# First context scores between the last early value pieces, output bias per batch, one load moved

### Which function is being tuned?

```python
q = (layernorm(x) @ wq.T)   # 8 x 100 x 256, split into 16 heads
k = (ctx @ wk.T)            # 8 x 361 x 256
v = (ctx @ wv.T)
attn = softmax(q @ k.T / 4) # per batch and head: 100 x 361
x = x + tanh(g) * ((attn @ v) @ wo.T + bo)
...
```

### What was edited?

The first two scores are issued among the last early pieces: score 0 behind piece 17 of 0 to 19, score 1 behind piece 18. The wait for all four last pieces is split: piece 17 (bank 7) before score 2, the others before the first shifted scores. The bias is added by batch, in the third quad of each batch. The queries of batch 1 are loaded ahead of the second half of its keys.

```diff
+SCORES_AFTER = {len(EARLY) - 3: [0], len(EARLY) - 2: [1]}
...
             load_k(1, 0)
-            load_k(1, 1)
             sp.wait_ge(s("c_qst0"), 128)
             load_q(1)
+            load_k(1, 1)
...
-            link(nc.vector.tensor_tensor(x[:], x[:], grow[:].unsqueeze(1).to_broadcast([T, NB, D]), ALU.add))
+
+            def add_output_bias(b):
+                link(nc.vector.tensor_tensor(x[:, b, :], x[:, b, :], grow[:], ALU.add))
...
                     row_max(t + AHEAD, range(2, 4))
+                if g == 2:
+                    add_output_bias(b)
...
                     early(n)
+                    for m in SCORES_AFTER.get(n, ()):
+                        scores(m)
                     n += 1
...
             pe.wait_ge(s("c_vones"), 2)
-            for piece in EARLY[-len(KV_BANKS):]:
-                pe.wait_ge(s(read_out(piece)[0]), read_out(piece)[1])
             pe.wait_ge(s("q_low"), 2 * KT)
+            early_read(len(EARLY) - 3)
...
-            for n in range(4 * AHEAD):
+            for n in range(2, 4 * AHEAD):
                 scores(n)
+            for m in (len(EARLY) - 4, len(EARLY) - 2, len(EARLY) - 1):
+                early_read(m)
```

More of the change, by code:

```diff
@@ L1992, in _ @@
                         last.then_inc(s("o_pe"), 1)
[L1994 to L2005, removed]
-            for piece in EARLY[-len(KV_BANKS):]:
-                pe.wait_ge(s(read_out(piece)[0]), read_out(piece)[1])
-            pe.wait_ge(s("q_low"), 2 * KT)
             def scores(n):
@@ L2019, in scores, with early_read @@
                    True, True).then_inc(s("c_s"), 1)
+            n = len(FIRST)
+            for half in range(3):
+                for _ in BEFORE[half][n if half == 0 else 0:]:
+                    if half and EARLY[n] == BEFORE[half][BETWEEN]:
+                        c_queries(half - 1)
+                    if EARLY[n] == KS[BACK[1][0]][0]:
+                        pe.wait_ge(s("ld_ctx1"), 48)
+                    early(n)
+                    for m in SCORES_AFTER.get(n, ()):
+                        scores(m)
+                    n += 1
+                if half < 2:
+                    ln_pe("c", range(NB // 4 * half, NB // 4 * (half + 1)))
+            def early_read(n):
+                pe.wait_ge(s(read_out(EARLY[n])[0]), read_out(EARLY[n])[1])
+            pe.wait_ge(s("c_vones"), 2)
+            pe.wait_ge(s("q_low"), 2 * KT)
+            early_read(len(EARLY) - 3)
             def self_scores(n):
```

### What did one profiled run look like?

The page is one execution under the profiler, slowest core; times in us unless marked ns, Lnnn a source line. Parts: engine busy times, 40 slices in busy tenths (PEclk is TensorE's granted clock), DMA queues, the critical chain, the costliest instruction groups (busy, mean ns, idle before and its releaser), DMA issues.

```text
span 510.5 us, 9060 instructions
## 1 busy us (share of the span) xinstructions
PE 477.6 (94%) x3274; PEld 322.0 (63%) x3274; DVE 263.6 (52%) x656; ACT 193.4 (38%) x483; POOL 146.6 (29%) x177
## 2 busy tenths in 40 slices
PE   8999898999999989999999998799899899999991
PEld 7477654445557668888888876677667574444440
DVE  4746552122134686566669886786642226124351
ACT  2333131111113445555565666889841122100000
POOL 2320114010117125423336333330010775002142
PEclk9999889999999989999999999999998999999997
DMA  7999904579974686974623544368440254011100
GB/s 243 418 316 417 401 32 117 185 301 381 406 272 132 207 251 197 278 242 153 202 93 123 163 133 118 131 195 288 148 191 0 79 163 121 1 56 37 30 17 20
DMA packets 33829, 92.61 MB, mean 181 GB/s; under 512 B 7949, under 2 KB 19149, under 8 KB 30584
## 3 DMA queue, kind: packets, MB, share of 16 engines
q1 hardware_dynamic: 27576, 79.82, 45.4%
q0 software_dynamic: 5776, 12.13, 7.7%
q10 hardware_dynamic: 432, 0.07, 0.1%
HBM read 73.91 MB, written 18.43 MB: 181 GB/s over the span
## 4 chain that ended last, share of the span: by engine, by line
PE 77%; DVE 10%; issue 4%; ACT 3%; DMA 2%; POOL 2%; POOLq 0%; SPq 0%; DVEq 0%; ACTq 0%
PE pb L1634 71%; DVE nmx L1440 1%; POOL xs_dram L679 1%; DVE prob L1447 1%; PE pb L1849 1%; DVE nmx L1384 1%; DMA hN<-yt_dram 1%; PE pb L1644 1%; DVE hN L1158 1%; DVE x L1327 1%; PE pb L1958 1%; PE pb L1813 1%; PE pb L2091 1%; DMA xs_dram<-arena,slot 1%; DVE ctxbuf L1400 1%
## 5 line engine op out<-in xcount | busy, mean ns | idle before, releaser
L1634 PE MATMUL pb<-split 128*100 128x362 f32 (+3 forms) x352 | 84.5, 323 | 2.5 <-DVE nmx L1384 1.6
L1634 PE MATMUL pb<-ring,big 128*116 (+1 forms) x232 | 76.8, 578 | 0.0
L1384 DVE TENSOR_REDUCE nmx<-pb 100x1 f32<-100x361 f32 x128 | 62.2, 526 | 24.1 <-PE pb L1634 22.6
L1634 PEld LDWEIGHTS pb<-split 128*100 128x100 f32 (+2 forms) x352 | 59.8, 179 | 10.9 <-DVE nmx L1384 4.4
L1634 PEld LDWEIGHTS pb<-ring,big 128*116 128x116 f32 (+1 forms) x232 | 31.2, 162 | 42.0 <-issue 40.9
L1022 ACT ACTIVATE big<-pb 121x400 f32<-121x400 f32 (+1 forms) x96 | 48.2, 505 | 18.7 <-PE pb L1634 16.0
L740 POOL TENSOR_TENSOR shift<-consts,nmx 100x400 fp32r<-100x400 f32 x32 | 28.3, 885 | 70.5 <-DVE nmx L1384 67.3
L1634 PE MATMUL pb<-hT,wgu 128*128 128x400 f32 (+1 forms) x112 | 36.4, 464 | 3.2 <-ACT tT L955 1.3
L1634 PE MATMUL pb<-shift 100*121 100x400 f32 (+1 forms) x96 | 34.7, 361 | 0.0
L659 POOL TENSOR_TENSOR rstd<-std,minus_half 100x2 f32<-100x2 f32 (+2 forms) x13 | 11.8, 905 | 69.8 <-DVE std L1476 36.8
L1634 PE MATMUL pb<-wdn,big 128*100 128x256 f32 x128 | 29.2, 380 | 1.3 <-DVE big L1513 1.3
(11 more groups left out here) (277 smaller groups left out, 839.1 us busy)
## 6 DMA issues: line engine op xcount, KB each, us to landing
ring<-in_e_gate_up SPq DMA_DIRECT2D x12, 1024.0 KB, 9.8
split<-kx_dram SPq DMA_DIRECT2D x16, 724.0 KB, 5.1
ring<-in_e_down SPq DMA_DIRECT2D x12, 512.0 KB, 6.8
kx_dram<-split POOLq DMA_DIRECT2D x16, 362.0 KB, 4.5
ctxbuf<-in_e_gate_up SPq DMA_DIRECT2D x4, 1024.0 KB, 13.1
ring<-in_w_experts SPq DMA_DIRECT2D x4, 1024.0 KB, 8.3
ctxbuf<-in_ctxT SPq DMA_DIRECT2D x5, 726.0 KB, 11.3
split<-qx_dram SPq DMA_DIRECT2D x32, 100.0 KB, 2.5
```

Of the source, the lines that this page charges most:

```text
L1384: nc.vector.tensor_reduce(nmx[:, t % 4, q:q + 1], PB[SB[n % 3]][0:T, 0:CTX], AX.X, ALU.max, negate=True) \
L1634: return nc.tensor.matmul(o, l, r, start=start, stop=stop)
```

### How long did it take before?

| what | value |
|---|---|
| time, median of 3 | 509.9 us (508.43 to 510.93) |
| profiled execution: own time, span | 512.28 us, 510.5 us |
| TensorE matmul busy | 477.6 us (94%) |
| VectorE busy | 263.6 us (52%) |
| ScalarE busy | 193.4 us (38%) |
| GpSimd busy | 146.6 us (29%) |
| chain that ended last | TensorE 77%, VectorE 10%, issue 4%, ScalarE 3%, DMA 2%, GpSimd 2% |
| mean granted TensorE clock | 0.98 |

### Faster or slower?

The kernel now needs 0.63% more time.

| | before | after |
|---|---|---|
| time, median of 12 runs each | 510.77 us (507.74 to 512.13) | 513.35 us (509.5 to 516.05) |
| ratio | | 1.0063, 95% interval 1.0037 to 1.0088 |
| profiled execution: own time, span | 512.28 us, 510.5 us | 515.01 us, 513.2 us |

The change made the kernel slower by 0.6%; 508.5 us was forecast, between 506.3 and 510.4.

A forecast was written before the change was run, and what follows sets the result against it. Behind the start TensorE was taken to set the pace, with VectorE waiting for it; 509.9 us less 1.4 us for the earlier start gave 508.5 us, between 506.3 and 510.4.

The forecast's parts named there:

- The early start: Passage from early pieces to attention: first two scores among the last pieces bring maxima, first diagonal and shifted scores 1.4 us earlier.
- so the 1.4 us should stay until the end: Attention behind the start: TensorE sets the pace, so the whole 1.4 us won at the start remains in the final time.
- 1.6 us of TensorE waiting for maxima: From 174 to 300 us: TensorE waits only 1.6 us for maxima, VectorE 22.2 us for TensorE.
- no wait for these queries shows: Query loads of batch 1: the profile before shows no wait for them, so loading them sooner should gain nothing.
- The moved load should gain nothing: Queries of batch 1 loaded ahead of its second key half: no gain claimed from this order.
- Two quads of room: Second key half of batch 1, now loaded later: it has two quads more in which to land.
- The additions: Eight at 0.3 to 0.45 us in VectorE's idle time; rival: delays of 3.2 us, 511.7 us; slower by over 0.5%: 0.06.

### Why was the prediction wrong?

**Main cause.** TensorE reaches the first score of batch 1 before that batch's queries have landed. In the changed kernel it idles there for 3.35 us (188.59 to 191.94 us, the last load landing at 191.9), and the half clock behind it costs 2.3 us more: from that score to the second group of weighted values the kernel takes 12.72 us, where the kernel before takes 10.38. With these queries stored and loaded with batch 0's, and nothing else changed but the place of the neighbouring transfers, the wait and the half clock were gone and the kernel took 510.83 us: a ratio to the kernel before of 0.9993 (0.9962 to 1.0023), against 1.0063 (1.0037 to 1.0088) for the change as it was made. The granted clock of the runs goes the same way: 0.985 in the mean of the 12 runs of the changed kernel, 0.990 in 35 runs of the kernel before, 0.989 with the queries early. It is not the whole loss: with all scores put back behind the last piece, and so without this wait, the kernel still took 1.0045 (1.0011 to 1.0079) of the kernel before.

**The early start was sized rightly.** The prediction said that first diagonal and first shifted scores come 1.4 us earlier. The first diagonal came 1.53 us earlier. Without its wait the first score of batch 1 would have come 9.99 us (188.59 - 178.60) after the first of the last value pieces; it came at 11.36 us in a kernel with only the additions moved: 1.37 us.

**The step that failed: "so the 1.4 us should stay until the end".** The prediction took the start to be 1.4 us earlier and everything behind it to follow. It took from a total over 126 us, 1.6 us of TensorE waiting for maxima, that nothing else sets the pace, and from "no wait for these queries shows" that they had time to spare. A total of waits says nothing of a transfer that lands just in time. The queries of batch 1 landed at 191.9 us in the kernel before and were wanted at 192.24: 0.3 us of spare time, which the timeline would have shown beside the issue of these loads (185.47 to 187.95). In the kernel with only the additions moved it was 0.1 us: landed at 187.2 + 4.1 = 191.3 us, wanted at 191.40. Their issue is held by the landing of their own store in DRAM, not by TensorE: the last store was issued at 180.7 us and landed 4.7 us later before, at 179.6 and 4.5 after. Counted from a common mark, the start of the last value pieces (180.15 us before, 178.60 after), the first is issued at 5.32 us before (185.47 - 180.15) and at 5.48 after (184.08 - 178.60). A start 1.4 us earlier had to overtake them. The last load lands 11.75 us from the mark before and 13.30 after.

**The overtaken loads also became slower.** The maxima came earlier, and with them the stores of the next keys that GpSimd issues behind the second diagonal: at 188.77 us before, when the query loads had all been issued (187.95); at 185.69 after, among them. One of the four issues then took 1.51 us where the others took 0.55 to 0.63, and the last load landed 5.0 us after its issue in place of 4.5. No run took the stores away alone, but four traces side by side fit them: the last load took 3.6 us from issue to landing with all scores put back (neither the second key half nor a key store issued ahead of it), 4.5 in the kernel before (the key half), 5.0 in the changed kernel (the stores) and 6.3 with the loads in the old order (both). Of the 3.35 us of waiting about 1.8 come from the score being wanted earlier (12.09 - 9.99 = 2.10 us from the mark, less the 0.3 of spare time), and 1.55 from the loads landing later. The Trainium skill says, on the page "DMA: Bandwidth & Descriptors", section "Issuing engines are not separate DMA queues", that transfers issued from different engines run on the same 16 DMA engines and interleave. The traces agree: in the changed kernel with another 724 KB of keys issued ahead of them, the last of these loads took 6.3 us in place of 5.0.

**"The moved load should gain nothing"** (the queries of batch 1 loaded ahead of the second half of its keys) fits neither trace that bears on it. With the early start it helps there: with the loads put back in the old order TensorE idles 4.38 us at the same score in place of 3.35, and the kernel took 516.03 us, a ratio of 1.0099 (1.0068 to 1.0131). With all scores put back behind the last piece, and load and additions left as changed, it hurts there: 512.81 us, against 511.61 with the additions alone, a difference in time that ten runs of each do not settle. The key half then starts at 187.98 us, just ahead of the key stores at 188.58; ScalarE waits 4.19 us for a store to land and TensorE 1.84 us behind it. Two quads of room were also less than they seemed, as the first quads are short: in the changed kernel the first shift of quad 0 starts at 184.03 us and that of quad 1 at 185.98.

**The additions** of the bias by batch were named as the strongest way to a loss, at 3.2 us. Only one of the eight shows as a new wait of TensorE. That one, at 275.75 us in the kernel with the additions alone, stood before a rotation on VectorE that then took 1.11 us in place of 0.56. In the kernel before, this rotation started at 276.55 us, just ahead of GpSimd's diagonal (276.71), and the diagonal took 1.11; with the addition in front it started at 276.20, behind the diagonal (275.91), which took 0.96. Over the attention that kernel lost 0.65 us against the kernel before between the second group of weighted values and the last diagonal (from 0.69 us ahead to 0.04). In time it is not settled: 1.0022 (0.9991 to 1.0053).

**The sum, in the two traces from the mark to the last diagonal.** The first score of batch 1 without its wait 2.10 us earlier (12.09 - 9.99; 0.7 us of it because this execution of the kernel before also ran at half clock at the start, 0.50 from 186 to 188 us and 0.66 from 188 to 190), the wait 3.35, the half clock 2.34, the later part 0.65: 4.24 us later. As the changed kernel's execution stood 1.55 us ahead at the mark, the spans differ by 2.7 us. That the medians differ by as much (2.58) is chance: the lead was there long before anything that the change moves (the same 14 matmuls start at 69.49 us before and 67.91 after, with a granted clock of 0.84 and 1.00 from 60 to 80 us). So the two traces show more loss behind the mark than the medians do, and the terms of this sum are those of two executions.

What stays open: whether the early start could win its 1.4 us at all. With the queries early it did not, as the start then waited 1.07 us for batch 0's queries and TensorE 0.97 us behind a key store.

### What carries over to other kernels?

Before you start a stage earlier, take for each of its first inputs the moment it lands and the moment it is first wanted; an input with less spare time than you mean to gain will take the gain, and a wait of TensorE may cost more than its length, by the clock behind it (here 2.3 us on top of 3.35). Ask also which transfers the earlier engine will trigger, and which loads they will meet. A table of waits lists only what was late, never what was just in time.

### What did the runs show of the hardware that was not expected?

- A wait of 3.35 us took TensorE's granted clock to 0.50 until past 196 us, 4 us after work had resumed at 191.94, though TensorE was busy all that time: 2.3 us of loss. The Trainium skill, "TensorE: Matmul & The Clock Gate", section "What's actually happening", says that the gate follows how busy the engine has been recently, and that it has a full and a half rate; the trace agrees. With a wait of 0.97 us at 195 us, in the kernel with the queries early, the clock stayed at 1.00 up to 206 us.
- The same gaps at the start do not always lower it. The kernel before and the one with only the additions moved both idled 0.89 us and then waited for maxima; in the first trace the clock was 0.50 from 186 to 188 us and 0.66 to 190, in the second 1.00, which was worth about 0.7 us of the 12 us from the mark to batch 1.
- Neighbours set a small load's time: the last of four 100 KB loads took 3.6 to 6.3 us from issue to landing over the traces here, by what else was in flight.
